# Last attention of a five-stage graph kernel: the rows of exponentials are multiplied by their inverse sums before they are turned

## The chip, the cores and the metric

One core of one Trainium2 chip runs the whole program. The metric is the device time of one execution in microseconds (us); the program before took 2907.39 us, the median of 3 runs (2906.47 to 2909.19). PE is TensorE, PEld its weight load, ACT is ScalarE, DVE is VectorE, POOL is GpSimd, SP is SyncE.

## The reference

64 graphs of 128 nodes with 384 features go through four layers: a masked attention of 12 heads, two rounds of a gated graph layer, a third graph layer, and a last attention of 12 heads. Each layer's input is normalised, cut at zero, and its output added to the features. Only the last attention matters here. For a graph with features `h` (128 x 384) and a matrix `encoding_bias` (128 x 128) that all heads share:

```python
q = (x @ Wq.T).reshape(B, N, NUM_HEADS, HEAD)      # 12 heads of 32
k = (x @ Wk.T).reshape(B, N, NUM_HEADS, HEAD)
v = (x @ Wv.T + bv).reshape(B, N, NUM_HEADS, HEAD)
a = jnp.einsum('bnhd,bmhd->bhnm', q, k) * SCALE + encoding_bias[:, None, :, :]
pad_mask = jnp.all(a == 0, axis=-1)
a = jnp.where(pad_mask[..., None], -jnp.inf, a)
a = jnp.nan_to_num(jax.nn.softmax(a, axis=-1))     # rows that are all zero give zeros
o = jnp.einsum('bhnm,bmhd->bnhd', a, v).reshape(B, N, HIDDEN)
return o @ Wo.T + bo
```

## The kernel before

Four graphs form a quad; there are 16 quads and 64 graphs. Each layer is a phase in which every engine runs its own instruction stream in order; semaphores tie the streams together. A phase is cut in iterations `j`, one per quad, and each iteration in 16 slots `n`. Every engine goes through the same slots, and a plan (a dictionary of slot numbers for the four graphs of a quad) says in which slot an engine issues which step. A slot number of 16 or more lies in the next iteration. In iteration `j` PE projects quad `j` to q, k and v, while the attention of quad `j-1` (and the end of that of `j-2`) and the turning of `h` of quad `j+1` lie between the pieces. Iterations 2 to 13 are a hardware loop whose body holds two of them, so that the loop's edge comes every second quad. In the last two iterations there is nothing left to project.

The projections of a quad are 10 tiles of 3 pieces, 9 matmuls each: six tiles q and k (128x512), four tiles v (128x384). `load` in the plan says how the 30 pieces are spread over the slots.

The last attention of a graph `g`, in the order of its steps, with the function and the slot (of graph 0; each next graph is 4 later):

- `scores` (PE, slot 0, L670): 12 heads q times k into the PSUM tile `ps_r`. It waits until both halves of the turned exponentials of graph `g-2` have been copied from the same tile.
- `bias_scores` (DVE, slot 0, L877): adds the bias, 128x1536, from PSUM to the SBUF tile `sc`, of which there are two.
- `row_maxima` (DVE, slot 1, L883): negated maxima, 12 per row, to `nm`.
- `halve` (POOL, slot 1, L1045): sums the rows of `sc` in seven passes of half the length each (`fold`), to find rows that are all zero.
- `shift_empty` (DVE, slot 3, L891, L894, L899): three passes on 12 numbers a row, which turn maximum and sum into the shift of the exponential; for an empty row it is -200, so that its exponentials vanish.
- `exponentials` (ACT, slots 3, 4, 5, L804): 12 instructions in three pieces, in place in `sc`, with the sum of each row as a second output.
- `turn_probs` (PE, slot 6, L704): 12 transposes back into `ps_r`, the unscaled exponentials. Each half of them is copied to `pt`, the first by ACT (L816), the second by DVE (L918).
- `invert_sums` (DVE, slot 7, L930, L932): clamp and reciprocal of the sums.
- `values` (PE, slot 8, L721, L729): 12 products with v give the unscaled output, turned, in `ps_o`. A second set of 12 products spreads the inverse of each row over 32 partitions, in a bank of the projections (`BANK["inverse", g]`).
- `divide_turned` (DVE, slot 9, L950, L955): copies the inverses from PSUM, multiplies the output by them.
- `take_oT_hi` (ACT, slot 10, L824) and `take_oT_lo` (POOL, slot 10, L1062): high and low part of the scaled output.
- `project_out` (PE, slot 14, L755 to L757): 9 matmuls with Wo; `take_y` (DVE, slot 15, L978) adds them to the features, to which POOL has added `bo` (L1083).

The other work on the same engines is the normalisation of the next quad (statistics L379 and moments L121 to L388 on DVE, `norm_rstd` on POOL at slot 4, `norm_apply` on ACT L411), the turning of `h` (PE L426) with its high half on ACT (L443) and its low half on DVE (L451), and the copies of the projections (q and k by ACT, L793; v by DVE, L909).

Of the kernel before, what the change touches and what calls it, by code (L numbers as in the profile page):

```python
# [33 lines left out]
G = 4  # L34
# [6 lines left out]
def due(value):  # L41
# [27 lines left out]
LAYER3_PLAN = dict(ATTENTION_PLAN, halve=[1, 5, 9, 13], invert=[7, 11, 15, 19], oT=[10, 14, 18, 22],  # L69
                   out=[14, 18, 22, 26], y=[15, 19, 23, 27], load=[15, 12, 16, 32])  # L70
# [425 lines left out]
def attention_phase(nc, ctx, name, quads, consts, x_in, x_out, adj, weights, m0, first, bv, bo=None, bq=None, bk=None,  # L496
# [24 lines left out]
    oT = [sb(f"oT{i}", [P, C, P], F32) for i in range(2)]  # L521
    bv_rows = sb("bv_rows", [P, D], F32)
    rows = [(bv_rows, bv)]
    if masked:
# [8 lines left out]
        shifts = nm  # L533
        out_rows = [sb(f"out_rows{i}", [P, D], F32) for i in range(2)]
        rows_ready = sem("rows_ready")
    else:
        pad = sb("pad", [P, HPC, C], F32)
        sums = [sb(f"sums{i}", [P, HPC, C], F32) for i in range(2)]
        shifts = [sb(f"shift{i}", [P, HPC, C], F32) for i in range(2)]
        bo_rows = sb("bo_rows", [P, D], F32)  # L540
        rows.append((bo_rows, bo))
        oT_hi, oT_lo = sb("oT_hi", [P, C, P], F32R), sb("oT_lo", [P, C, P], F32R)
        pad_step, shift_ready, sums_kept, oT_ready = (
            sem(n) for n in ("pad_step", "shift_ready", "sums_kept", "oT_ready"))
        inv = sb("inv", [P, D], F32)
        xb_done, oT_hi_done, oT_lo_done, inverse_turned, inverse_taken = (
            sem(n) for n in ("xb_done", "oT_hi_done", "oT_lo_done", "inverse_turned", "inverse_taken"))
# [7 lines left out]
    o_taken, y_made = sem("o_taken"), sem("y_made")  # L555
# [18 lines left out]
    starts = []  # L574
    for n in range(SLOTS):
        if not masked:
            starts += [("inverse", back, g) for back, g in due_in(n, PLAN["values"])]
        starts += [("tile", 0, k // C) for k in pieces(n) if k % C == 0]
    BANK = {(kind, i): ph.ps_proj[r % 2] for r, (kind, _, i) in enumerate(starts)}

    def wait_bank(pe, j, kind, i):


        r = [(k, at) for k, _, at in starts].index((kind, i))
        while True:
            r -= 2
            if r < 0:
                r, j = r + len(starts), j - 1
            last, back, at = starts[r]
            if isinstance(j, int) and j < 0:  # L590
                return
            if last == "inverse" and real(j - 1 - back):
                pe.wait_ge(inverse_taken, G * (j - 1 - back) + at + 1)
                return
            if last == "tile" and real(j):
                if at < 2 * C:
                    pe.wait_ge(qk_taken, 2 * C * j + at + 1)
                else:
                    pe.wait_ge(v_taken, G * j + at - 2 * C + 1)
                return  # L600
# [52 lines left out]
    def _(pe):  # L653
# [20 lines left out]
        def project(j, par, k):  # L674
# [9 lines left out]
            if c == 0:  # L684
                wait_bank(pe, j, "tile", t)
            bank = BANK["tile", t]
# [7 lines left out]
        def turn_probs(q, g):  # L694
# [12 lines left out]
        def values(j, q, par, g):  # L707

# [7 lines left out]
            if due(e):  # L716
                pe.wait_ge(rows_ready if masked else oT_ready, e)
# [6 lines left out]
            if not masked:  # L724
# [17 lines left out]
        def project_out(q, g):  # L742
# [11 lines left out]
            for c in range(C):  # L754
                mm(out, oT_hi[:, c, :], ph.w_hi[3][:, c, :], start=(c == 0), stop=False)  # L755
                mm(out, oT_hi[:, c, :], ph.w_lo[3][:, c, :], start=False, stop=False)  # L756
                last = mm(out, oT_lo[:, c, :], ph.w_hi[3][:, c, :], start=False, stop=(c == C - 1))  # L757
            last.then_inc(y_made, 1)

        def iteration(j, par):  # L760
            for n in range(SLOTS):
                for back, g in due_in(n, PLAN["scores"]):
                    scores(j - 1 - back, (par + 1 + back) % 2, g)
                for back, g in due_in(n, PLAN["values"]):
                    values(j, j - 1 - back, (par + 1 + back) % 2, g)
# [15 lines left out]
    def _(act):  # L781

        def take_qk(j, par, t):
# [9 lines left out]
            nc.scalar.activation(dst[:, oc, :], BANK["tile", t][:], ACT.Identity, bias=b,  # L793
                                 scale=q_scale if t % 2 == 0 else 1.0).then_inc(qk_taken, 1)

        def exponentials(q, g, p):
# [21 lines left out]
        def take_oT_hi(q, g):  # L818
            if not real(q):
                return  # L820
            act.wait_ge(oT_ready, G * q + g + 1)
            if due(G * q + g):
                act.wait_ge(y_made, G * q + g)
            nc.scalar.activation(oT_hi[:], oT[g % 2][:], ACT.Identity).then_inc(oT_hi_done, 1)  # L824

        def iteration(j, par):
            if masked and isinstance(j, int) and j == 0:
                act.wait_ge(bs_ready, 1)
            for n in range(SLOTS):
# [8 lines left out]
                if not masked:  # L838
                    for back, g in due_in(n, PLAN["oT"]):
# [1244 lines left out]
```

## Time and profile before

| | us |
|---|---|
| median of 3 runs | 2907.39 |
| the profiled execution | 2902.61 |
| its span, first to last instruction | 2900.8 |
| span of the last attention's own loads to the end, about | 2090 to 2900.8 |
| PE busy over the span | 2639.1 (91%) |
| DVE busy | 2127.4 (73%) |
| ACT busy | 1578.0 (54%) |
| POOL busy | 1437.2 (50%) |

The rows shown further down are of this one profiled execution. A line of the timeline gives start, duration, engine, line, operation, tiles written and read, and in square brackets how long the engine had been idle and what released it. Matmuls are pipelined and overlap, so the spacing of their starts says more than their durations. A quad is taken from the start of one score matmul to that four graphs later.

### The profile page before, as it was taken

To read this page: it belongs to the slowest core of one execution; us is meant where nothing else is said; L and a number is where in the kernel's file an instruction comes from. 1 tells how busy PE (TensorE), PEld (TensorE's weight loads), DVE (VectorE), ACT (ScalarE), POOL (GpSimd) and SP (SyncE) were. 2 spreads that over 40 slices of the span, in tenths; PEclk is the share of its full clock that TensorE was granted. 3 is DMA by queue.
4 is the path that set the end of the run, shared out by engine and by line. 5 is a ranking of instruction groups with operands and counts; after the bars stand their busy time and mean duration, and the time that the engine had idled before them with its cause. 6 is when DMAs were issued, how large, how long until landed. Compare 5 with 4: busy or idle time off the path is not lost. (4 is left out here: it accounts for less than half of the span.)

```text
span 2900.8 us, 64723 instructions
## 1 busy us (share of the span) xinstructions
PE 2639.1 (91%) x20928; PEld 2297.9 (79%) x20928; DVE 2127.4 (73%) x4994; ACT 1578.0 (54%) x4413; POOL 1437.2 (50%) x1789
## 2 busy tenths in 40 slices
PE   7999999879999978999995999999589988988997
PEld 5888888768888867989984988888377777777776
DVE  5888878747888874777876788877667766777765
ACT  5888887745445442544443334343256666666665
POOL 2666666733434340545543245454445555555554
PEclk9999999979999988999996999999699999999998
DMA  2111111121121213233233111112200101010100
GB/s 93 52 51 51 51 51 51 54 90 52 64 76 51 82 45 106 73 108 106 75 126 116 36 56 65 61 52 70 92 18 27 52 27 52 26 52 27 52 16 34
DMA packets 147041, 176.95 MB, mean 61 GB/s; under 512 B 5824, under 2 KB 146880, under 8 KB 146880
## 3 DMA queue, kind: packets, MB, share of 16 engines
q1 hardware_dynamic: 146880, 174.74, 18.5%
q8 instruction: 109, 1.79, 0.3%
q14 instruction: 52, 0.43, 0.0%
HBM read 111.81 MB, written 62.91 MB: 60 GB/s over the span
## 5 line engine op out<-in xcount | busy, mean ns | idle before, releaser
L1045 POOL TENSOR_TENSOR l_fold<-l_fold 128x384 f32<-128x384 f32 (+5 forms) x768 | 358.1, 466 | 60.2
L475 PE MATMUL l_ps_proj<-w_hi,l_hT_hi 128*128 128x384 f32 x960 | 363.0, 378 | 23.5 <-DVE l_v L909 11.8
L1045 POOL TENSOR_TENSOR l_fold<-l_sc 128x768 f32<-128x768 f32 x128 | 235.2, 1838 | 279.3 <-DVE l_sc L877 166.9
L477 PE MATMUL l_ps_proj<-w_hi,l_hT_lo 128*128 128x384 f32 x960 | 323.5, 337 | 0.0
L476 PE MATMUL l_ps_proj<-w_lo,l_hT_hi 128*128 128x384 f32 x960 | 323.3, 337 | 0.0
L804 ACT ACTIVATE l_sc<-l_sc,l_shift 128x128 f32<-128x128 f32 x768 | 296.7, 391 | 13.0 <-DVE l_shift L899 13.0
L466 PE MATMUL l_ps_proj<-l_hT_hi,w_hi 128*128 128x512 f32 x576 | 248.3, 431 | 21.0 <-ACT l_qT L793 15.6
L704 PE MATMUL l_ps_r<-ident,l_sc 128*128 128x128 f32 x1536 | 198.6, 281 | 57.9 <-ACT l_sc L804 50.0
L704 PEld LDWEIGHTS l_ps_r<-ident,l_sc 128*128 128x128 f32 x1536 | 176.7, 144 | 80.3 <-issue 59.4
L804 ACT ACTIVATE l_sc<-l_sc,l_nm 128x128 f32<-128x128 f32 x768 | 239.0, 394 | 0.5 <-DVE l_nm L883 0.4
L468 PE MATMUL l_ps_proj<-l_hT_hi,w_lo 128*128 128x512 f32 x576 | 229.2, 398 | 0.0
L467 PE MATMUL l_ps_proj<-l_hT_lo,w_hi 128*128 128x512 f32 x576 | 228.6, 397 | 0.0
L475 PEld LDWEIGHTS l_ps_proj<-w_hi,l_hT_hi 128*128 128x128 f32 x960 | 181.1, 189 | 55.4 <-DVE l_v L909 17.2
L883 DVE TENSOR_REDUCE l_nm<-l_sc 128x12 f32<-128x1536 f32 x128 | 223.0, 1742 | 0.1
L451 DVE SCALAR_TENSOR_TENSOR l_hT_lo<-l_ps_t,l_hT_hi 128x384 fp32r<-128x384 f32 x186 | 103.1, 555 | 152.4 <-ACT l_hT_hi L443 92.3
L816 ACT ACTIVATE l_pt<-l_ps_r 128x768 f32<-128x768 f32 x192 | 149.1, 810 | 99.2 <-PE l_ps_r L704 98.5
L476 PEld LDWEIGHTS l_ps_proj<-w_lo,l_hT_hi 128*128 128x128 f32 x960 | 181.5, 189 | 8.5
L477 PEld LDWEIGHTS l_ps_proj<-w_hi,l_hT_lo 128*128 128x128 f32 x960 | 180.5, 188 | 0.0
L466 PEld LDWEIGHTS l_ps_proj<-l_hT_hi,w_hi 128*128 128x128 f32 x576 | 110.0, 191 | 65.5 <-ACT l_qT L793 25.9
L443 ACT ACTIVATE l_hT_hi<-l_ps_t 128x384 fp32r<-128x384 f32 x186 | 90.3, 485 | 121.0 <-PE l_ps_t L426 119.7
L877 DVE TENSOR_TENSOR l_sc<-l_ps_r,l_adj 128x1536 f32<-128x1536 f32 x64 | 112.2, 1753 | 57.1 <-PE l_ps_r L670 57.1
L804 ACT ACTIVATION_READ_ACCUMULATOR l_sc<-l_sc,l_shift 128x1 f32 x768 | 146.1, 190 | 0.8 <-issue 0.8
(285 smaller groups left out, 7859.7 us busy)
## 6 DMA issues: line engine op xcount, KB each, us to landing
l_x<-mid SPq DMA_DIRECT2D x32, 768.0 KB, 4.6
mid<-l_x SPq DMA_DIRECT2D x30, 768.0 KB, 3.9
l_x<-in_x_dram SPq DMA_DIRECT2D x16, 768.0 KB, 4.7
l_adj<-in_adj_dram SPq DMA_DIRECT2D x48, 256.0 KB, 4.6
l1a_x<-mid SPq DMA_DIRECT2D x16, 768.0 KB, 6.8
l1b_x<-mid SPq DMA_DIRECT2D x16, 768.0 KB, 6.7
h_mid<-l1a_cs SPq DMA_DIRECT2D x15, 768.0 KB, 4.7
mid<-l1b_x SPq DMA_DIRECT2D x15, 768.0 KB, 7.8
```

The source lines that it names most:

```text
L466: mm(bank[:], hi, self.hT_hi[par][:, c, :], start=(c == 0), stop=False)
L467: mm(bank[:], hi, self.hT_lo[par][:, c, :], start=False, stop=False)
L468: return mm(bank[:], lo, self.hT_hi[par][:, c, :], start=False, stop=(c == C - 1))
L475: mm(out, hi, self.w_hi[m][:, c, :], start=(c == 0), stop=False)
L476: mm(out, hi, self.w_lo[m][:, c, :], start=False, stop=False)
L477: return mm(out, lo, self.w_hi[m][:, c, :], start=False, stop=(c == C - 1))
L704: last = nc.tensor.transpose(square[:, i, c, :], sc[g % 2][:, i, c, :], ph.ident[:])
L804: last = nc.scalar.activation(sc[g % 2][:, i, c, :], sc[g % 2][:, i, c, :], ACT.Exp, bias=shifts[g % 2][:, i, c:c + 1], **row_sum)
L816: nc.scalar.activation(half(pt[g % 2], k), half(square, k), ACT.Identity).then_inc(pt_taken[k], 1)
L877: nc.vector.tensor_tensor(sc[g % 2][:], square, over(over(b, C, 1), HPC, 1), ALU.add).then_inc(scores_taken, 1)
L883: nc.vector.tensor_reduce(nm[g % 2][:], sc[g % 2][:], AX.X, ALU.max, negate=True).then_inc(negmax_done, 1)
L1045: nc.gpsimd.tensor_tensor(fold[:, :, :, 0:n], wide[:, :, :, 0:n], wide[:, :, :, n:2 * n], ALU.add)\
```

## The change

The softmax is finished before the turning: `sc` is multiplied in place by the inverse sum of its row, heads of index 0 and 1 of each group by DVE (`half(sc, 0)`), those of index 2 and 3 by POOL (`half(sc, 1)`), each over 128x768 elements. The products that spread the inverses, the copy of them and the multiplication of the output are dropped. ACT takes the high part of the output straight from PSUM and DVE the low part (it was POOL's). The exponential is shifted by the plain maximum and starts once the first fold has read `sc`; the other six folds come two slots later, and an empty row now gets the inverse zero. The plan is shifted: exponentials in four pieces from slot 2, inverses and scaling at slot 6, turning at 7, values at 9, output's parts at 10; the pieces of projection are spread anew. `oT_hi` and `oT_lo` have two buffers. The first attention keeps its instructions and their order.

```diff
-LAYER3_PLAN = dict(ATTENTION_PLAN, halve=[1, 5, 9, 13], invert=[7, 11, 15, 19], oT=[10, 14, 18, 22],
-                   out=[14, 18, 22, 26], y=[15, 19, 23, 27], load=[15, 12, 16, 32])
+LAYER3_PLAN = dict(ATTENTION_PLAN, exp=[2, 6, 10, 14], exp_pieces=4, halve=[1, 5, 9, 13], halve_on=[3, 7, 11, 15],
+                   invert=[6, 10, 14, 18], scale=[6, 10, 14, 18], turn=[7, 11, 15, 19], pt=[7, 11, 15, 19],
+                   values=[9, 13, 17, 21], o=[10, 14, 18, 22], out=[14, 18, 22, 26], y=[15, 19, 23, 27],
+                   load=[15, 15, 9, 10])
...
@@ turn_probs
             pe.wait_ge(scores_taken, min(e + 2, GRAPHS) if isinstance(q, int) else e + 2)
-            pe.wait_ge(exp_done, e + 1)
+            if masked:
+                pe.wait_ge(exp_done, e + 1)
             for k in range(2):
+                if not masked:
+                    pe.wait_ge(scaled[k], e + 1)
                 for i in (2 * k, 2 * k + 1):
...
@@ values
             if due(e):
-                pe.wait_ge(rows_ready if masked else oT_ready, e)
+                pe.wait_ge(rows_ready if masked else oT_lo_done, e)
...
-            if not masked:
-                pe.wait_ge(rc_ready, e + 1)
-                wait_bank(pe, j, "inverse", g)
-                for c in range(C):
-                    for i in range(HPC):
-                        last = nc.tensor.matmul(BANK["inverse", g][HD * i:HD * (i + 1), c * P:(c + 1) * P],
-                                                over(rc[:, i, c], HD, 1), ph.ident[:], start=True, stop=True)
-                last.then_inc(inverse_turned, 1)
...
@@ exponentials
             if p == 0:
-                act.wait_ge(negmax_done if masked else shift_ready, G * q + g + 1)
+                act.wait_ge(negmax_done, G * q + g + 1)
+                if not masked:
+                    act.wait_ge(folded, FOLDS * (G * q + g) + 1)
...
-                                            bias=shifts[g % 2][:, i, c:c + 1], **row_sum)
+                                            bias=nm[g % 2][:, i, c:c + 1], **row_sum)
...
+        def take_o_hi(q, g):
...
+            act.wait_ge(pv_done, e + 1)
+            if due(e - 1):
+                act.wait_ge(y_made, e - 1)
+            nc.scalar.activation(oT_hi[g % 2][:], chunks(ps_o), ACT.Identity).then_inc(oT_hi_done, 1)
...
@@ invert_sums, on DVE
+            dve.wait_ge(folded, FOLDS * (e + 1))
...
+            nc.vector.tensor_scalar(pad[:], nm[g % 2][:], 0.0, 1.0, ALU.is_equal, ALU.mult).then_inc(pad_step, 1)
+            dve.wait_ge(pad_step, 2 * e + 1)
+            nc.vector.scalar_tensor_tensor(out=pad[:], in0=totals[g % 2][:], scalar=0.0, in1=pad[:], op0=ALU.is_equal,
+                                           op1=ALU.mult).then_inc(pad_step, 1)
+            dve.wait_ge(exp_done, e + 1)
+            nc.vector.reciprocal(inv[:], sums[g % 2][:]).then_inc(inv_done, 1)
+            dve.wait_ge(pad_step, 2 * e + 2)
+            dve.wait_ge(inv_done, e + 1)
+            if due(e):
+                dve.wait_ge(scaled[1], e)
+            nc.vector.scalar_tensor_tensor(out=rc[:], in0=pad[:], scalar=0.0, in1=inv[:], op0=ALU.is_equal, op1=ALU.mult)\
+                .then_inc(rc_ready, 1)
+
+        def scale_probs(q, g):
+            if not real(q):
+                return
+            dve.wait_ge(rc_ready, G * q + g + 1)
+            probs = half(sc[g % 2], 0)
+            nc.vector.tensor_tensor(probs, probs, over(half(rc, 0), P, 3), ALU.mult).then_inc(scaled[0], 1)
...
+        def take_o_lo(q, g):
...
+            dve.wait_ge(oT_hi_done, e + 1)
             if due(e - 1):
...
+                dve.wait_ge(y_made, e - 1)
+            nc.vector.tensor_tensor(oT_lo[g % 2][:], chunks(ps_o), oT_hi[g % 2][:].bitcast(F32), ALU.subtract)\
+                .then_inc(oT_lo_done, 1)
...
@@ on POOL: halve takes the steps it does, and
+        def scale_probs(q, g):
+            if not real(q):
+                return
+            pool.wait_ge(rc_ready, G * q + g + 1)
+            probs = half(sc[g % 2], 1)
+            nc.gpsimd.tensor_tensor(probs, probs, over(half(rc, 1), P, 3), ALU.mult).then_inc(scaled[1], 1)
...
                 for back, g in due_in(n, PLAN["halve"]):
-                    halve(j - 1 - back, g)
+                    halve(j - 1 - back, g, range(FOLDS if masked else 1))
...
+                    for back, g in due_in(n, PLAN["scale"]):
+                        scale_probs(j - 1 - back, g)
+                    for back, g in due_in(n, PLAN["halve_on"]):
+                        halve(j - 1 - back, g, range(1, FOLDS))
-                    if real(j) and n in (2, 6, 10, 14):
+                    if real(j) and n in (0, 4, 8, 12):
```

## Rows read from the trace of the kernel before

**Rows 1.** Busy time by stretch: a steady quad and the end (columns in the first line).
```profile
core 0: us, PE busy (x) PEld busy (x) DVE busy (x) ACT busy (x) POOL busy (x), PEclk, DMA share, GB/s
2288.05:2334.86 46.81, 43.26 (x475) 36.51 (x474) 34.06 (x63) 30.96 (x120) 27.30 (x39) 1.00 0.12 41
...
2837.80:2900.80 63.00, 42.48 (x527) 37.23 (x525) 35.33 (x63) 30.92 (x132) 26.60 (x39) 0.85 0.07 26
```

**Rows 2.** Waits in that quad: us in total, times, longest.
```profile
PE l_ps_r L704 <- ACT l_sc L804: 1.8, 2, 1.1
```

**Rows 3.** Timeline of PE: start, us, engine, line, operation.
```profile
2281.58 1.53 PE L704 MATMUL l_ps_r<-ident,l_sc 128*128 128x128 f32 x12 [0.56 <-ACT l_sc L804]
...
2285.21 0.39 PE L466 MATMUL l_ps_proj<-l_hT_hi,w_hi 128*128 128x512 f32 x1
...
2285.90 0.39 PE L466 MATMUL l_ps_proj<-l_hT_hi,w_hi 128*128 128x512 f32 x1
...
2288.05 0.95 PE L670 MATMUL l_ps_r<-l_kT,l_qT 32*128 32x128 f32 x24
...
2289.61 0.84 PE L729 MATMUL l_ps_proj<-ident,l_rc 128*32 128x128 f32 x24
2290.38 0.50 PE L466 MATMUL l_ps_proj<-l_hT_hi,w_hi 128*128 128x512 f32 x1
```

**Rows 4.** Timeline of DVE, a graph from its weighing on.
```profile
2276.40 1.76 DVE L877 TENSOR_TENSOR l_sc<-l_ps_r,l_adj 128x1536 f32<-128x1536 f32 x1 [1.04 <-PE l_ps_r L670]
...
2278.75 0.17 DVE L388 TENSOR_SCALAR l_ve<-l_var 128x4 f32<-128x4 f32 x1
...
2279.95 1.74 DVE L883 TENSOR_REDUCE l_nm<-l_sc 128x12 f32<-128x1536 f32 x1
2283.15 0.96 DVE L918 COPY l_pt<-l_ps_r 128x768 f32<-128x768 f32 x1 [1.45 <-PE l_ps_r L704]
...
2286.26 0.85 DVE L930 TENSOR_SCALAR l_rc<-l_sums 128x12 f32<-128x12 f32 x1
...
2289.07 1.76 DVE L877 TENSOR_TENSOR l_sc<-l_ps_r,l_adj 128x1536 f32<-128x1536 f32 x1 [1.69 <-PE l_ps_r L670]
```

**Rows 5.** Timeline of POOL over the same time.
```profile
2280.33 1.82 POOL L1045 TENSOR_TENSOR l_fold<-l_sc 128x768 f32<-128x768 f32 x1
...
2286.07 1.01 POOL L1062 TENSOR_TENSOR l_oT_lo<-l_oT,l_oT_hi 128x384 fp32r<-128x384 f32 x1 [0.70 <-ACT l_oT_hi L824]
...
2290.91 1.84 POOL L1045 TENSOR_TENSOR l_fold<-l_sc 128x768 f32<-128x768 f32 x1 [2.85 <-DVE l_sc L877]
```

**Rows 6.** Timeline at 2058; line L168: ns min/median/max.
```profile
2057.89 1.67 DVE L168 TENSOR_TENSOR w_lo<-w_raw,w_hi 128x1152 fp32r<-128x1152 f32 x1 [0.87 <-ACT w_hi L162]
2058.31 2.11 POOL L1976 TENSOR_TENSOR l_cs<-l_cs,l_gamma_rows 128x384 f32<-128x384 f32 x1
...
L168 DVE TENSOR_TENSOR w_lo<-w_raw,w_hi x15: 1357/1359/2148, 12.7 to 2069.3; 128x1152 fp32r<-128x1152 f32 x15
```

**Rows 7.** Groups of ACT in the quad: busy us, mean ns, idle before.
```profile
L804 ACT ACTIVATE l_sc<-l_sc,l_shift 128x128 f32<-128x128 f32 x48 | 18.6, 392 | 0.0
...
L411 ACT ACTIVATE l_hn<-l_x,l_shift,l_rstd 128x384 f32 x4 | 2.8, 699 | 0.0
...
L443 ACT ACTIVATE l_hT_hi<-l_ps_t 128x384 fp32r<-128x384 f32 x4 | 1.9, 481 | 1.9 <-PE l_ps_t L426 1.9
```

**Rows 8.** Timeline of PE and DVE in the last quad.
```profile
2841.23 0.95 PE L670 MATMUL l_ps_r<-l_kT,l_qT 32*128 32x128 f32 x24
...
2846.75 0.95 DVE L918 COPY l_pt<-l_ps_r 128x768 f32<-128x768 f32 x1
...
2847.84 0.95 PE L670 MATMUL l_ps_r<-l_kT,l_qT 32*128 32x128 f32 x24 [0.18 <-DVE l_pt L918]
...
2866.31 1.50 PE L704 MATMUL l_ps_r<-ident,l_sc 128*128 128x128 f32 x12 [2.88 <-ACT l_sc L804]
...
2869.31 0.95 PE L670 MATMUL l_ps_r<-l_kT,l_qT 32*128 32x128 f32 x24
...
2874.76 2.65 PE L704 MATMUL l_ps_r<-ident,l_sc 128*128 128x128 f32 x12 [3.06 <-ACT l_sc L804]
```

More of the change, by code:

```diff
@@ L572, in attention_phase, with wait_bank @@
     TAKE = [[t for t in range(TILES) if C * t + C - 1 in pieces(n)] for n in range(SLOTS)]
-    starts = []
-    for n in range(SLOTS):
-        if not masked:
[L577 to L600, printed above, removed]
+    def wait_bank(pe, j, t):
+        if t < 2 and due(G * (j - 1) + 3 + t):
+            pe.wait_ge(v_taken, G * (j - 1) + 3 + t)
+        elif 2 <= t < 2 * C + 2:
+            pe.wait_ge(qk_taken, 2 * C * j + t - 1)
+        elif t >= 2 * C + 2:
+            pe.wait_ge(v_taken, G * j + t - 2 * C - 1)
     def outs_before(slot):
@@ L764, in iteration @@
                 for back, g in due_in(n, PLAN["values"]):
-                    values(j, j - 1 - back, (par + 1 + back) % 2, g)
+                    values(j - 1 - back, (par + 1 + back) % 2, g)
                 for back, g in due_in(n, PLAN["turn"]):
@@ L838, in iteration @@
                 if not masked:
-                    for back, g in due_in(n, PLAN["oT"]):
-                        take_oT_hi(j - 1 - back, g)
+                    for back, g in due_in(n, PLAN["o"]):
+                        take_o_hi(j - 1 - back, g)
                 for t in TAKE[n]:
@@ L1011, in iteration @@
                         take_probs(j - 1 - back, g, 1)
-                    for back, g in due_in(n, PLAN["exp"]):
-                        shift_empty(j - 1 - back, g)
                     for back, g in due_in(n, PLAN["y"]):
@@ L1017, in iteration @@
                     invert_sums(j - 1 - back, g)
+                if not masked:
+                    for back, g in due_in(n, PLAN["scale"]):
+                        scale_probs(j - 1 - back, g)
+                    for back, g in due_in(n, PLAN["o"]):
+                        take_o_lo(j - 1 - back, g)
                 for t in TAKE[n]:
@@ L1031, in _, with halve @@
     def _(pool):
-        def halve(q, g):
+        def halve(q, g, steps):
             if not real(q):
@@ L1037, in halve @@
             e = G * q + g
-            pool.wait_ge(exp_done if masked else scores_taken, e + 1)
-            if due(e):
-                pool.wait_ge(rc_ready if masked else shift_ready, e)
-            n, wide = P // 2, sc[g % 2]
-            for k in range(FOLDS):
-                if k > 0:
-                    pool.wait_ge(folded, FOLDS * e + k)
-                nc.gpsimd.tensor_tensor(fold[:, :, :, 0:n], wide[:, :, :, 0:n], wide[:, :, :, n:2 * n], ALU.add)\
-                    .then_inc(folded, 1)
-                n, wide = n // 2, fold
+            for k in steps:
+                n, wide = P >> k + 1, sc[g % 2] if k == 0 else fold
+                out = fold[:, :, :, 0:n]
+                if k == 0:
+                    pool.wait_ge(exp_done if masked else scores_taken, e + 1)
+                if k == 0 and masked and due(e):
+                    pool.wait_ge(rc_ready, e)
+                if not masked and k == FOLDS - 1:
+                    out = totals[g % 2][:].unsqueeze(3)
+                    if due(e - 1):
+                        pool.wait_ge(rc_ready, e - 1)
+                if due(FOLDS * e + k):
+                    pool.wait_ge(folded, FOLDS * e + k)
+                nc.gpsimd.tensor_tensor(out, wide[:, :, :, 0:n], wide[:, :, :, n:2 * n], ALU.add).then_inc(folded, 1)
+        def scale_probs(q, g):
+            if not real(q):
+                return
+            pool.wait_ge(rc_ready, G * q + g + 1)
+            probs = half(sc[g % 2], 1)
+            nc.gpsimd.tensor_tensor(probs, probs, over(half(rc, 1), P, 3), ALU.mult).then_inc(scaled[1], 1)
         def add_rows(q, g):
```

85 lines of the change are left out of this document (22 added, 63 removed).

## The prediction

> **What bounds the kernel now.** I read the timeline by the starts of the score matmuls, then the busy time of one steady quad, its waits, and single engines in it. Only the last attention changes. A quad without a loop edge runs 46.81 us (2288.05 to 2334.86) with PE modelled busy for 43.26, DVE 34.06, ACT 30.96 and POOL 27.30 [rows 1]: PE is the bound, and of its 3.6 us of idle 1.8 stand ahead of the turning of the exponentials, on ACT's last exponential [rows 2]. So the change takes work from the right engine. Whether this shows depends on the chain that takes PE's place, which I walk below.
>
> **What is removed.** After the values products, 24 records fill the inverse rows: from 2289.61 to the next projection at 2290.38, 0.77 us of PE per graph [rows 3], 3.1 us per quad. DVE loses the copy of the inverse and the product with it, and gains the low half of the output, itself one pass over 128x384 from PSUM: one pass less. POOL loses the low half, 1.01 us [rows 5]. The exponentials no longer wait for POOL's seven folds, only for the first, so ACT's last exponential stops being what PE waits for: between DVE's weighing of a graph and the use of its sums there is now more than one graph's period for 12 exponentials. One takes 392 ns [rows 7], twelve 4.7 us, and the other work of ACT in that time is some 4 us.
>
> **What is added.** The multiplication over half the rows, 128x768 from SBUF with an inverse repeated along the row, once on DVE and once on POOL. DVE: the weighing is 1.76 us for 1536 elements [rows 4], and the copy of 768 is 0.96 [rows 4], so 0.96 us. From below: half the weighing, 0.88. POOL: the first fold, two inputs and 768 outputs, takes 1.82 to 1.84 us [rows 5]; I take 1.83, between 1.0 (the half-size pass, which it cannot undercut) and 2.1. They depend on the same semaphore and would start together. But the trace shows such passes not running side by side. DVE's tiny pass on 12 elements at 2286.26 took 0.85 us and ended with POOL's pass of 2286.07 to 2287.08 [rows 4, 5]. In the other direction, DVE's pass with both inputs in SBUF began at 2057.89 and took 1.67 us where the least of its 15 took 1.36; POOL's pass that was issued behind it, at 2058.31, took 2.11 us [rows 6] where its kind of that size takes about 1.0: it ended 1.0 us after DVE's. DVE sees its own semaphore about as early as POOL or earlier (POOL starts 0.08 after DVE's weighing ends [rows 4, 5]), so I let DVE go first: POOL's half ends 0.96 + 0.1 + 1.83 = 2.9 us after the inverses instead of 1.9.
>
> The Trainium skill (SBUF — State Buffer, Who interferes with whom) states that a VectorE instruction with two SBUF inputs contends with a GpSimd instruction that reads SBUF, and that whoever issues first has the shared ports for the whole instruction while the other fully blocks. By that rule the two halves add up, by a reading in which both engines have their own way they lie side by side; the trace agrees with the rule in the rows just named, and a sum without it stands below as a rival.
>
> **The new chain.** DVE works in order: weigh(g), maxima(g), then the inverses of g-1, its half of g-1, and a slot later the copy of the turned rows of g-1. The scores of g+1 need that copy, and the next weighing needs those scores. So one period of a graph is at least, counted from the start W of the weighing:
> - First fold on POOL: 1.76 + 0.08 + 1.83 = 3.67. The maxima end earlier, at 1.67 + 1.74 = 3.41 [rows 4], but the pass on pad behind them reads and writes SBUF and has to wait for the fold, as the 0.85 above did. (If it does not, 0.3 less.)
> - Two pad passes, reciprocal, product: four small passes, 0.64 together by DVE's 0.16 to 0.2 steps, end at 4.31.
> - DVE's half, from 4.35 to 5.31; POOL's half to 7.2.
> - Second half of the turning: 0.15 to start; twelve take 1.57 from start to the copy (2281.58 to 2283.15 [rows 3, 4]), so six about 0.95: the copy starts at 8.3, ends at 9.25.
> - Copy to scores 0.14 (2846.75 + 0.95 to 2847.84 [rows 8]), scores to weighing 1.02 (2288.05 to 2289.07 [rows 3, 4]): next W at 10.4.
> PE does not lengthen it: behind the turning it has two pieces of projection at 0.69 (2285.21 to 2285.90 [rows 3]), as long as the copy. Four graphs: 41.6 us. What stands in DVE's queue within the chain is not alike in the four graphs of a quad:
> - Graph 0: the statistics pass behind the copy, +0.2.
> - Graph 1: the moments come between weighing and maxima, and POOL does rstd ahead of the fold. Before, the fold ended at 2280.33 + 1.82 = 2282.15, 5.75 after the weighing's start at 2276.40 [rows 4, 5]. The order of these is unchanged, so 5.75 for 3.67: +2.1.
> - Graph 2: the low half of hT comes ahead of the inverses and waits for ACT's high half, 0.48 [rows 7], which stands behind the last three exponentials, a projection's copy and a normalising pass of 0.70 [rows 7]. ACT started these exponentials late because of graph 1's fold. I get DVE's pass at W + 4.95 and the inverses at 5.4: +1.9; from below 0.5, if ACT is ready.
> - Graph 3: two takings of v and one low half ahead of the inverses, about 0.48 each, and a third v and low half between copy and weighing: +1.8; from below 1.4.
> Sum: four times 10.41 is 41.6, and 6.0: 47.7 (unrounded) against 46.8. +0.9 in each of the 15 quads that project and attend: +13. PE then idles some 8 us in a quad: its 3.1 are given back as waiting. The loop's edge (every second quad) costs PE what it did.
>
> **The ends.** The last quad has no projections; its scores start at 2841.23 to 2869.31, and the span ends 31.5 us later [rows 8]. New: three periods, 31.2 for 28.1. After the last scores: weighing at 1.0, first exponential at 4.8, 12 of them with two copies of ACT between to 10.6, inverses and both halves to 14.2, turning and copy to 16.3, values 17.7, high and low half 19.3, the nine output products and their addition 23, and 2.3 to the end as now: 25.3 for 31.5, since the seven folds and the chain of four passes behind the values are gone. Together -3. The first quad: its pipeline fills by the same chain; 0, within 2.
>
> Sum: +13 - 3 = +10. The profiled execution took 2902.61 us (span 2900.8 and 1.8 around it), which gives 2913; the median of the runs shown is 4.8 above it, 2907.39, and I forecast on it: **2918 us**.
>
> **Rivals.**
> - *Shorter waits in the chain* (0.20). Same mechanism, but ACT is ready in graphs 2 and 3: 1.4 + 0.4 less, 45.9 per quad, -0.9 x 15 - 3 = -17: 2890. For it: ACT is busy for 31 of 47 us. Against: its queue is in order and graph 1's fold is late anyway.
> - *The halves overlap after all* (0.10), PE is the bound again. 1.05 less in each graph and 2.0 in graph 1's pad, near 42 us per quad, above PE's 43.26 - 3.1 = 40.2 of busy time. -4.5 x 15 - 6 = -74: 2834. Against it: rows 4 to 6.
> - *POOL gets in first* (0.15), the slower side. Then DVE's half ends after POOL's: 0.04 + 1.83 + 0.96 = 2.9 before the first half can be turned, and the second follows 0.6 later: +0.67 in 64 graphs, +43 on the forecast: 2961. It decides if POOL reads the semaphore earlier than DVE. For it: both wait for one event.
> - *The clock falls in the new waits* (0.08). After an idle of 3.06 us twelve transposes took 2.65 us, after one of 2.88 they took 1.50 [rows 8]; the granted clock was 0.85 in the last 63 us, 1.00 in the steady quad [rows 1]. My waits are 1.2 to 1.5 each, two in a graph with six transposes between them. If they run together, 1.1 more per graph in part of the graphs: +50, 2968.
> - *The change does no more than its PE part* (0.05): -3.1 x 15 and -6: 2855.
> The forecast itself has 0.42, with a range of its own from 2903 to 2935.
>
> **How the numbers follow.** About 0.2% (6 us) is what a measurement of this kernel can tell from none. Faster: 0.20 + 0.10 + 0.05 and 0.02 of the forecast, 0.37; same 0.13, all of the forecast's; slower: the remaining 0.27 of it and 0.23, 0.50. For 8 in 10 the range runs from 2862 (leaves out the overlap and the bare PE part) to 2965 (leaves out most of the clock case).
>
> **What would show it.** Right: PE idle of over 1 us ahead of the second six transposes in nearly every graph, released by POOL's multiplication; that multiplication at 2.7 to 2.9 us where it starts beside DVE's; POOL fold ahead of the pad passes; score starts some 10.7, 12.5, 12.3 and 12.2 apart. Wrong: both halves at their bare 0.96 and 1.83 from one start; or DVE's half at 2.8 (POOL first); or PE near full with 42 us quads; or a granted clock under 0.95 in the steady stage.

## The result and the profile after

The changed kernel took 2891.34 us (median of 5 runs, 2888.85 to 2895.49), the kernel before in the same series 2909.19 (2906.47 to 2918.66): a ratio of 0.9942, interval [0.9931, 0.9954]. It is 0.6% faster where 2918 us, 0.4% slower, was forecast. The time lies in the range, the sign is wrong. The profiled executions had spans of 2889.6 and 2900.8 us, 11.2 apart; this is the sum to be explained.

Of the changed kernel, first the page's busy shares and its row on the instruction queue, the queue that brings the engines' programs (packets, MB, share of the DMA engines):

```profile
PE 2611.2 (90%) x19392; PEld 2248.1 (78%) x19392; DVE 2162.0 (75%) x4930; ACT 1577.3 (55%) x4413; POOL 1516.6 (52%) x1789
...
q8 instruction: 60, 0.98, 0.1%
```

then busy time by stretch (four graphs of the loop, the quad scored in iteration 15, the end; columns as in [rows 1]), the waits of PE from 2100 to 2838 us (us in total, times, longest), and the group of POOL's multiplication (ns min/median/max of its 64 instructions):

```profile
2277.15:2324.98 47.83, 41.91 (x380) 33.57 (x379) 36.68 (x60) 31.00 (x120) 32.45 (x39) 1.00 0.12 38
2793.39:2834.30 40.91, 39.48 (x367) 32.71 (x367) 29.67 (x44) 28.82 (x120) 30.28 (x34) 1.00 0.06 21
2834.30:2889.60 55.30, 34.44 (x363) 27.97 (x363) 34.25 (x53) 25.93 (x111) 29.85 (x37) 0.88 0.08 29
...
PE l_ps_r L686 <- DVE l_sc L908: 26.1, 16, 3.9
PE l_ps_t L728 <- issue: 20.9, 26, 0.9
PE l_ps_r L686 <- POOL l_sc L1034: 17.4, 44, 0.5
PE l_ps_t L428 <- DVE l_x L950: 14.9, 27, 0.6
...
PE l_ps_r L649 <- issue: 1.4, 5, 0.3
...
L1034 POOL TENSOR_TENSOR l_sc<-l_sc,l_rc x64: 2241/2243/2250, 2138.0 to 2877.2; 128x768 f32<-128x768 f32 x64
```

The first stretch answers to the steady quad of [rows 1]: PE has fallen to 41.9 of 47.8 us (43.3 of 46.8 before). The chain sets the pace, and in the way it was drawn: PE waits no more for ACT's last exponential [rows 2] but for the two halves of the multiplication. POOL's half takes 2.24 us in every graph beside DVE's 0.96. (The 20.9 us ahead of L728 are called "issue", a time for which the profile names no releaser; but nearly all of these waits end 0.06 to 0.1 us after DVE's low half of the turned `h`, for which `project_out` waits.)

Counted from score matmul to score matmul (L670 before, L649 now), a quad in the loop has these four gaps:

| | graph 0 | graph 1 | graph 2 | graph 3 | quad |
|---|---|---|---|---|---|
| before | 10.3 | 12.7 | 12.0 | 11.7 | 46.7 to 46.8 |
| predicted | 10.7 | 12.5 | 12.3 | 12.2 | 47.7 |
| after | 10.1 or 10.4 | 12.8 | 12.4 | 12.2 | 47.5 to 47.8 |

So the steady quad was right. The 21 us between the forecast's +10 and the measured -11.2 lie elsewhere. The loop does two quads in a pass, and between its passes the kernel before lost time which the changed one does not. The first line is the kernel before, the second its waits of PE on the same instruction, the third its instruction queue:

```profile
2265.06 0.95 PE L670 MATMUL l_ps_r<-l_kT,l_qT 32*128 32x128 f32 x24 [2.44 <-issue]
...
PE l_ps_r L670 <- issue: 13.7, 5, 3.0
...
q8 instruction: 109, 1.79, 0.3%
```

and this the same place in the changed kernel:

```profile
2267.08 0.95 PE L649 MATMUL l_ps_r<-l_kT,l_qT 32*128 32x128 f32 x24 [0.28 <-issue]
```

"issue" is an idle time in which PE waited for nothing that the profile shows: 2.4 to 3.0 us at each of the five edges, 13.7 in all, now 1.4. The instruction queue shows 109 packets before, 60 after. Behind two of the five edges the clock fell too: the gap that follows is 11.90 and 12.98 us for 10.32, with a granted clock of 0.86 and 0.78.

The balance of the spans, before to after: the first score starts 1.24 earlier; the first quad takes 45.82 for 44.25, +1.57; the 12 quads of the loop 576.46 for 579.12, -2.66; the quad behind the loop -0.16; the next, scored in iteration 15, 40.91 for 45.35, -4.44; from the last quad's first score to the end 55.30 for 59.57, -4.27. Sum: -11.2. The quad scored in iteration 15, in the kernel before:

```profile
2795.88:2841.23 45.35, 41.83 (x464) 35.03 (x463) 30.16 (x49) 27.42 (x111) 25.86 (x37) 1.00 0.05 19
```

The loop's -2.66 is two things. Quads free of an edge make 12 x 46.75 = 561.0 before and 6 x 47.54 + 6 x 47.83 = 572.2 after, so +11.2 from the chain; what is left is 18.1 before and 4.2 after, -13.9. The 18.1 is the 13.7 of idle time and some 4 of the lower clock behind two edges. Of the 4.2, 1.7 lies at no edge but in the loop's first quad (graph 1 takes 14.12 there).

### The profile page after: what moved, and what is told of

Read it like the earlier page. It is cut to its first block and busy times, and to the rows that moved or that the text cites. A ratio compares the mean times of both kernels' runs of the same rounds, so it can differ in the third digit from the quotient of the medians.

```text
span 2889.6 us, 61662 instructions
## 1 busy us (share of the span) xinstructions
PE 2611.2 (90%) x19392; PEld 2248.1 (78%) x19392; DVE 2162.0 (75%) x4930; ACT 1577.3 (55%) x4413; POOL 1516.6 (52%) x1789
## 5 line engine op out<-in xcount | busy, mean ns | idle before, releaser
L779 ACT ACTIVATE l_sc<-l_sc,l_nm 128x128 f32<-128x128 f32 x1536 | 536.3, 392 | 47.3 <-POOL l_fold L1027 41.1
L1027 POOL TENSOR_TENSOR l_fold<-l_fold 128x384 f32<-128x384 f32 (+4 forms) x704 | 344.9, 490 | 51.6 <-issue 1.4
L686 PE MATMUL l_ps_r<-ident,l_sc 128*128 128x128 f32 x1536 | 208.5, 282 | 74.6 <-DVE l_sc L908 36.5
L1034 POOL TENSOR_TENSOR l_sc<-l_sc,l_rc 128x768 f32<-128x768 f32 x64 | 143.6, 2243 | 88.2 <-DVE l_rc L900 88.2
L428 PE MATMUL l_ps_t<-ident,l_hn 128*128 128x128 f32 x558 | 94.5, 279 | 71.4 <-ACT l_hn L413 52.7
L399 POOL TENSOR_TENSOR l_rstd<-l_ve,neg_half 128x4 f32<-128x4 f32 x48 | 48.8, 1016 | 188.4 <-DVE l_ve L390 188.4
```

The costliest lines, as they stand in the source:

```text
L1027: nc.gpsimd.tensor_tensor(out, wide[:, :, :, 0:n], wide[:, :, :, n:2 * n], ALU.add).then_inc(folded, 1)
L1034: nc.gpsimd.tensor_tensor(probs, probs, over(half(rc, 1), P, 3), ALU.mult).then_inc(scaled[1], 1)
```

## Experiments

Ratios are to the kernel before, from runs of the same series.

**1. Is the edge a matter of how long PE's program is?** The changed kernel, with its 12 values products issued twice: the loop's body has as many PE instructions again as before the change.

```diff
-            for c in range(C):
+            for _ in range(1 if masked else 2):
+              for c in range(C):
```

> The changed kernel, with the 12 products of exponentials and values issued twice in the last attention (same result): 24 more records of PE per graph, 0.68 us, as many as the inverse products had. Theory (length): before, the body of PE's loop was too long to be kept, was fetched anew at each loop edge (109 packets in the instruction queue, 60 after), and PE stood still for 2.4 to 3.0 us at each of six edges; the changed kernel lost that with the 24 records. Then here the stalls and the packets come back: near 105 packets, 2.4 to 3.0 us idle ahead of the scores at each edge, steady quads without an edge unchanged near 48.0 (the 0.68 lies in PE's waits), +15 us, 2906. Rival (waits): the stall vanished because PE now waits for VectorE and GpSimd often enough for its fetching to keep ahead. Those waits stay here, so the edges stay at 0.3 us, and the time rises by 0 to 5, 2891 to 2896.

Measured: 2938.2 us, ratio 1.0119 [1.0102, 1.0136]. Its page and its waits of PE (same columns as above; the window of the waits is 2260 to 2760):

```profile
q8 instruction: 109, 1.79, 0.3%
...
PE l_ps_r L649 <- issue: 12.5, 5, 3.8
```

109 packets again, and the idle time is back at all five edges. Quads free of an edge take 49.3 and 49.8, so 12 of them make 594; the loop took 615.3, and the 21 left over answer to the 18.1 of the kernel before (behind three of the five edges the next gap is 12.6 to 13.0 for 10.5, at a granted clock near 0.8). The rest of the added time, +1.7 to 2.0 in every quad, is that PE's products stand in the chain of three graphs out of four (gaps of 11.0, 13.07 and 12.85 for 10.35, 12.42 and 12.20). The expectation had put that at nothing, which is why 2906 was too low.

**2. The same from the other side.** The kernel before without its 12 inverse products, and without their turn in the two banks of the projections; the copy of the inverse reads the values' bank in their place, so the output is not divided by the sums.

```diff
-            if not masked:
-                pe.wait_ge(rc_ready, e + 1)
...
-                        last = nc.tensor.matmul(BANK["inverse", g][HD * i:HD * (i + 1), c * P:(c + 1) * P],
-                                                over(rc[:, i, c], HD, 1), ph.ident[:], start=True, stop=True)
-                last.then_inc(inverse_turned, 1)
```

> The kernel before without the 12 products that spread the inverse sums (their PE instructions alone; VectorE keeps its copy, now of the output tile, and its product, so that the output is not divided by the sums). Theory (length): packets near 60, no idle of over 0.5 us at the loop edges, and the PE-bound quads get shorter by 0.77 per graph less what ACT and VectorE take back, 1.5 to 3 us: 2909 - 15 - 15 x 2.2 = 2861 us (2850 to 2872). Rival (waits): PE is still the busy engine here, so the stalls of 2.4 to 3.0 us at the edges stay: 2876.

Measured: 2887.97 us, ratio 0.9943 [0.9926, 0.9959]: 60 packets, no idle time at the edges (the gap there is 11.0), as the theory has it. But by the theory it should have taken 2861 us, 27 less. Some 16 of these are found in graph 2, whose gap is 12.65 in the first quad of the loop and 14.2 in ten of the next eleven. Even where the clock holds, 12.64 is 0.7 more than the 11.96 of the kernel before, some 10 us in all; why was not traced. Timeline of PE there, and busy time with the granted clock (1.00 is 2.4 GHz, 0.50 the lower level of 1.2):

```profile
2341.21 2.41 PE L702 MATMUL l_ps_r<-ident,l_sc 128*128 128x128 f32 x12 [2.47 <-ACT l_sc L794]
...
2320.00:2345.00 25.00, 20.91 (x181) 17.06 (x180) 17.24 (x35) 17.32 (x62) 14.69 (x23) 0.93 0.00 0
```

Twelve transposes take 2.41 us instead of 1.5, behind an idle time of 2.47. PE was relieved, had to wait longer for ACT, and then in most quads ran at a lower clock (in two, behind the same wait of 2.49, it did not).

**3. A step or a slope?** The values products twice in graphs 0 and 1 of a quad alone, and in 0, 1 and 2.

```diff
-            for c in range(C):
+            for _ in range(1 if masked or g >= 2 else 2):
+              for c in range(C):
```

> The changed kernel with its 12 values products issued twice in graphs 0 and 1 of a quad alone (same output, 96 more PE records in the loop's body of two quads). Counted by records, the body then has 758 + 48 matmuls... per two quads 758 + 48 = 806 and as many weight loads, 1611, between the changed kernel's 1515 (60 packets of the instruction queue, 0.3 us idle at an edge) and the 1897 of the kernel before (109 packets, 2.4 to 3.0 us). Theory (a step: the body either stays with the engine as a whole or is fetched anew as a whole on each pass): 60 packets and 0.3 us still, or 109 and 2.4 us or more, nothing between; 1611 is nearer to the short body, so I expect 60, and a time some 6 us over the changed kernel's for the products. Rival (each stretch beyond a point is fetched by itself, so packets and idle time grow with the length): some 72 packets and 0.9 us at an edge.

> The same with the values products twice in graphs 0, 1 and 2 of a quad (the same output): some 830 matmuls and as many weight loads per two quads, 1659 records, if one set of 12 products adds 24 records in a pair of quads, or 1803 if it adds 96 as the removal of the inverse products did (1897 - 1515 = 382 for 8 sets). Theory (a step): packets either 60 or 109, idle time at an edge either 0.3 or 2.4 us and more; here I lean to the short side, 60. Rival (growth with the length): between 72 and 97 packets and 0.9 to 2 us at an edge.

The counts of records in these two expectations are off: doubling the values of one graph in every quad adds 48 matmuls and 48 loads to two quads. The measured counts stand in the windows of two quads, each kernel's row in this order: changed kernel, 2 of 4, 3 of 4, kernel before.

```profile
2314.62:2410.46 95.84, 84.07 (x758) 67.21 (x757) 73.30 (x118) 62.03 (x236) 64.43 (x77) 1.00 0.12 38
```

```profile
2373.44:2471.90 98.46, 86.68 (x852) 69.83 (x853) 73.50 (x118) 62.05 (x237) 64.39 (x76) 1.00 0.11 37
...
q8 instruction: 62, 1.02, 0.1%
```

```profile
2375.85:2475.42 99.57, 87.91 (x901) 71.12 (x901) 73.45 (x118) 61.99 (x237) 64.39 (x76) 1.00 0.11 37
...
q8 instruction: 63, 1.03, 0.1%
...
PE l_ps_r L649 <- issue: 1.5, 5, 0.4
```

```profile
2311.79:2409.72 97.93, 88.08 (x949) 74.28 (x948) 68.41 (x127) 61.94 (x236) 54.59 (x77) 0.98 0.12 39
```

| records in the body | 1515 | 1705 | 1802 | 1897 |
|---|---|---|---|---|
| packets | 60 | 62 | 63 | 109 |
| idle at five edges, us | 1.4 | 1.4 | 1.5 | 13.7 |

It is a step between 1802 and 1897 records of matmuls and loads, not a slope. (One run of each, 2919.84 and 2928.49 us beside 2905.92 of the kernel before. The added products cost 28 and 37 us over the changed kernel, not 6: they lengthen the gaps of graphs 2 and 3 by 0.65 us each, with 3 of 4 also that of graph 0, and in some quads graph 1 goes from 12.8 to 14.1 or more.)

What the step is: the packets are of 16 KB (1.79 MB in 109), and the trace tells when they move. The instruction queue of the kernel before, from 2260 to 2740 us, while the loop runs:

```profile
q8 instruction: 45, 0.74, 0.6%
```

That is 9 packets in each full pass of two quads. The changed kernel has none in the same window: no packet of instructions moves from 2245 to 2747 us. So the loop's body either stays with the engine over all passes or is fetched anew as a whole in each.

The Trainium skill (Runtime: NRT & Kernel Launch, Instruction fetch mechanics) states that TensorE's instruction memory holds 2048 instructions, that it is filled in 16 KiB blocks of 256, and that a taken branch whose target is not in the current window of two such blocks must wait for a fetch. The first two fit the runs: 8 blocks of 256 are 2048, and 1897 records with the branches and other control instructions of PE's program beside them can come to that while 1802 do not. The count of those others was not measured, so that the memory's size is the step is likely and not shown. The window of two blocks does not agree, and the measurement decides: the changed kernel's body of 1515 records is longer than 512 instructions, and its back edge fetched nothing.

**4. Who waits at the shared port?** POOL's half waits for DVE's half instead of for the inverses.

```diff
-            pool.wait_ge(rc_ready, G * q + g + 1)
+            pool.wait_ge(scaled[0], G * q + g + 1)
```

> The changed kernel, with GpSimd's half of the scaling waiting for VectorE's half. In the changed kernel both start within 0.05 us, VectorE's takes 0.957 us and GpSimd's 2.243, in all 64. Theory (one after the other): GpSimd's 2.24 holds 0.96 of standing still behind VectorE, its bare time is 1.3; here it starts 1.0 later, takes 1.3 us, and the time is unchanged within 5 us. Rival (side by side): 2.24 is its bare time, VectorE's half does not hold it; here it starts 1.0 us later and still takes 2.24, each graph gets about 0.9 us longer, +50 us, 2941.

Measured: 2913.46 us, ratio 1.0031 [1.0020, 1.0041].

```profile
L1034 POOL TENSOR_TENSOR l_sc<-l_sc,l_rc x64: 1468/1469/1472, 2141.4 to 2899.9; 128x768 f32<-128x768 f32 x64
...
2290.99 0.88 PE L686 MATMUL l_ps_r<-ident,l_sc 128*128 128x128 f32 x6 [1.47 <-DVE l_sc L908]
2292.53 1.54 PE L686 MATMUL l_ps_r<-ident,l_sc 128*128 128x128 f32 x6 [0.67 <-POOL l_sc L1034]
...
2292.53:2296.29 3.76, 3.75 (x13) 3.00 (x13) 1.42 (x2) 1.10 (x4) 3.37 (x7) 0.55 0.00 0
```

Alone, POOL's pass takes 1.47 us; the 2.24 beside DVE's 0.96 is 0.77 of standing still and 1.47 of work. The two do follow one another, DVE first. But the time was expected unchanged within 5 us and rose by 22. A gap grows by 0.2, as the end of POOL's half moves from 2.32 to 2.54 us behind the inverses. The rest is mostly graph 1 of every second quad of the loop, 14.67: behind idle times of 1.47 and 0.67 the granted clock is 0.55, near the 1.2 GHz level, and the same six transposes take 1.54 us for 0.88.

**5. DVE scales both halves.**

```diff
-            probs = half(sc[g % 2], 0)
-            nc.vector.tensor_tensor(probs, probs, over(half(rc, 0), P, 3), ALU.mult).then_inc(scaled[0], 1)
+            for k in range(2):
+                probs = half(sc[g % 2], k)
+                nc.vector.tensor_tensor(probs, probs, over(half(rc, k), P, 3), ALU.mult).then_inc(scaled[k], 1)
```

> The changed kernel, with both halves of the scaling on VectorE, one after the other; GpSimd scales nothing. Theory (the chain weigh, maxima, inverses, scaling, turning, copy sets the period): the second half is ready 1.84 us after the inverses instead of 2.29, 0.4 us less in a graph's period where that wait is the last, against 0.88 us more of VectorE in its queue, most of it in its idle time ahead of the copy (1.83 us): -0.3 x 64, 2872 us. Rival (VectorE's queue is the bound, or PE's second wait for the addition of the output is): 2891 to 2915.

Measured: 2915.2 us, ratio 1.0037 [1.0023, 1.0051]. The gaps are 10.7, 15.1 or 13.55, 12.1, 12.15. Graph 2 gains 0.3 as the theory had it; graphs 0 and 1 get 0.3 to 0.7 longer, as the rival (DVE's queue) had it, and the 15.1 is again a granted clock under 1 (0.86 in 2285 to 2297, behind an idle time of 2.22). Half and half is the better cut here.

**6. What makes graph 1 long?** GpSimd's addition of bo to the rows (L1066) stands ahead of graph 1's first fold. DVE's and POOL's timelines in the changed kernel:

```profile
2325.99 1.76 DVE L853 TENSOR_TENSOR l_sc<-l_ps_r,l_adj 128x1536 f32<-128x1536 f32 x1
...
2330.09 0.94 DVE L890 TENSOR_SCALAR l_pad<-l_nm 128x12 f32<-128x12 f32 x1
2331.07 1.77 DVE L892 SCALAR_TENSOR_TENSOR l_pad<-l_totals,l_pad 128x12 f32<-128x12 f32 x1
...
2333.07 0.17 DVE L900 SCALAR_TENSOR_TENSOR l_rc<-l_pad,l_inv 128x12 f32<-128x12 f32 x1
2333.27 0.96 DVE L908 TENSOR_TENSOR l_sc<-l_sc,l_rc 128x768 f32<-128x768 f32 x1
...
2329.99 1.01 POOL L1066 TENSOR_TENSOR l_x<-l_x,l_bo_rows 128x384 f32 x1
2330.96 1.85 POOL L1027 TENSOR_TENSOR l_fold<-l_sc 128x768 f32<-128x768 f32 x1
...
2333.32 2.24 POOL L1034 TENSOR_TENSOR l_sc<-l_sc,l_rc 128x768 f32<-128x768 f32 x1 [0.51 <-DVE l_rc L900]
```

The fold ends 6.8 us after the weighing began, not 5.75. Two passes over 12 elements, which take 0.33 and 0.17 in the graph before, take 0.94 and 1.77: one ends with POOL's addition, the other with its fold (the first reads a single tile in SBUF, so it is not the two-input case alone that is held). Moved by two half-steps:

```diff
-                    if real(j) and n in (0, 4, 8, 12):
+                    if real(j) and n in (2, 6, 10, 14):
```

> The changed kernel, with GpSimd's addition of bo back in slots 2, 6, 10, 14 instead of 0, 4, 8, 12. In graph 1 of each quad it stands ahead of the first fold, the fold ends 6.8 us after the weighing's start instead of the 5.75 of the kernel before, and VectorE's two passes on pad stand still behind both (0.94 and 1.77 us for 12 elements). Theory (shared way into SBUF, chain by VectorE): the fold and with it the inverses come 1.0 us earlier in graph 1, nothing else changes: -1.0 x 15, ratio to before 0.989 where the changed kernel has 0.994. Rival (PE or ScalarE binds in graph 1): no change, 0.994.

Measured: 2881.24 us, ratio 0.9912 [0.9896, 0.9929]. Graph 1's gap falls from 12.83 to 12.0 (12.08) in every quad.

The other cure is to let DVE find the pads two half-steps earlier, behind the fold of their own graph:

```diff
-            nc.vector.tensor_scalar(pad[:], nm[g % 2][:], 0.0, 1.0, ALU.is_equal, ALU.mult).then_inc(pad_step, 1)
...
+                    for back, g in due_in(n, [slot - 2 for slot in PLAN["invert"]]):
+                        find_pads(j - 1 - back, g)
```

> The changed kernel, with the two passes on pad issued two slots earlier, ahead of the next weighing, where GpSimd's folds have just ended. Theory: they are no longer held by the first fold, but VectorE's half of the scaling, also with two inputs in SBUF, now is in graph 1: it starts at the fold's end instead of 0.5 later. -0.5 in graph 1, -0.2 to 0 in the others: -8 to -12 us, ratio 0.990 to 0.9915. Rival (the hold is of no weight since the exponentials or PE are late): within 3 us of the changed kernel, 0.9935 to 0.995.

Measured: 2886.99 us, ratio 0.9928 [0.9911, 0.9944]. Less than expected. In the loop graph 1's gap is 12.5 to 12.6, those of graphs 2 and 3 get 0.2 to 0.3 shorter, and twice graph 1 took 14.1.

**7. The new wait for DVE's y.** PE's transposes of h wait 0.56 us for the y that DVE adds behind its copy, 27 times (L428 <- L950 above). DVE does y first:

```diff
-                    for back, g in due_in(n, PLAN["pt"]):
-                        take_probs(j - 1 - back, g, 1)
                     for back, g in due_in(n, PLAN["y"]):
                         take_y(j - 1 - back, g)
+                    for back, g in due_in(n, PLAN["pt"]):
+                        take_probs(j - 1 - back, g, 1)
```

> The changed kernel, with VectorE's addition of the projected output ahead of its copy of the turned exponentials in the same slot. In the changed kernel PE waits 0.56 us ahead of the turning of h for that addition (27 times, 14.9 us), and the scores of the next graph come behind the turning. Theory: this wait is in the chain of graphs 2 and 3; it goes, and the addition falls in VectorE's idle time ahead of the copy: -0.5 in two graphs of each quad, -15 us, ratio 0.989. Rival (the copy itself is what the scores wait for): 0.994.

Measured: 2878.98 us, ratio 0.9902 [0.9885, 0.9918]. The wait is gone and graphs 2 and 3 fall from 12.42 and 12.20 to 11.67 and 11.46. For four quads of the loop the quad is 46.3; from the fifth on graph 1 takes 14.15 to 14.4:

```profile
2422.80 0.85 PE L686 MATMUL l_ps_r<-ident,l_sc 128*128 128x128 f32 x6 [1.49 <-DVE l_sc L908]
2424.04 1.10 PE L686 MATMUL l_ps_r<-ident,l_sc 128*128 128x128 f32 x6 [0.40 <-POOL l_sc L1034]
...
2416.00:2422.80 6.80, 5.31 (x46) 4.30 (x45) 6.42 (x14) 3.88 (x15) 5.10 (x5) 1.00 0.00 0
2422.80:2426.00 3.20, 2.80 (x15) 2.37 (x16) 1.84 (x3) 2.55 (x9) 3.04 (x4) 0.77 0.00 0
2426.00:2434.00 8.00, 7.37 (x70) 5.17 (x69) 4.01 (x4) 6.07 (x21) 3.62 (x6) 0.88 0.00 0
```

The clock is 1.00 up to an idle time of 1.49, then 0.77 and 0.88. Yet the length of that idle time does not decide it alone: it is 1.40 to 1.49 in the first four quads too, and 1.5 in the changed kernel, and there the same six transposes take 0.85 to 0.88 us at 1.00.

**8. All three together.**

> The last three edits together. If each takes its piece of the same chain, they add up: graph 1 -1.4, graphs 2 and 3 -0.5 to -0.7 each, near -2.7 per quad, -40 us, ratio 0.980; PE is busy for 42 of then 45 us, so it does not stop this. Rival: after the first gain another engine is late, and the sum is no better than the best one, 0.988 to 0.990.

Measured: 2884.73 us, ratio 0.9926 [0.9909, 0.9943]: the rival is right, the gains don't add. The gaps are 10.85, 12.6, 11.4, 11.95, and the first and the last are 0.5 longer than with experiment 7 alone, which points at the early pads in DVE's queue.

**9. bo later and y first, pads left alone.**

> GpSimd adds bo in half-steps 2, 6, 10 and 14 and VectorE adds y ahead of its copy of pt: the two single changes together, the pad passes left where they are. Alone, the first made graph 1 of a quad 0.8 us shorter (12.83 to 12.0), and the second graphs 2 and 3 0.75 and 0.74 us shorter (12.42 to 11.67, 12.20 to 11.46), but made graph 1 longer (14.2 to 14.4), where TensorE idles 1.49 us ahead of the turning and then has granted clocks of 0.77 and 0.88. Theory (three links of one chain, and the idle time in graph 1 is what lowers the clock): with the bo addition out of graph 1 its idle time falls under that of the changed kernel, the clock stays at 1.00, and the gains add: quads of 10.4, 12.0, 11.7 and 11.5 us = 45.6, 1.9 to 2.2 under the changed kernel's 47.5 to 47.9, over some 14 quads: 2891 less 28 = 2863 us, a ratio to the kernel before of 0.984. Rival (the gains don't add, as with all three changes together: VectorE or the clock ends what the chain gave back): quads of 46.5 and more, 2875 to 2885 us, 0.989 to 0.993.

Measured: 2861.02 us (4 runs, 2858.92 to 2864.06), ratio 0.9848 [0.9831, 0.9864], the best of all.

```profile
2396.26:2441.74 45.48, 41.53 (x379) 33.71 (x378) 36.02 (x60) 31.00 (x118) 32.06 (x39) 1.00 0.12 40
...
2415.19 0.84 PE L686 MATMUL l_ps_r<-ident,l_sc 128*128 128x128 f32 x6 [0.69 <-DVE l_sc L908]
2416.43 0.87 PE L686 MATMUL l_ps_r<-ident,l_sc 128*128 128x128 f32 x6 [0.39 <-POOL l_sc L1034]
```

All 12 quads of the loop take 45.5 us (10.36, 12.0, 11.67, 11.46), each gap that of the single change that shortened it. The idle time ahead of graph 1's turning is 0.69 instead of 1.5, and the clock stays at 1.00 in the loop. The time forecast for it was 2863.

## Why the prediction was wrong

- **What bounds.** Right: PE in the steady quad of the kernel before (without the inverse products two of its gaps fall, from 12.7 to 12.0 and from 11.7 to 11.0, experiment 2), and after the change the chain through DVE's and POOL's queues. One sign it named is not there: PE's idle time ahead of the second six transposes is at most 0.5 us and not over 1.
- **The chain, 47.7 per quad.** Right in size, 47.5 to 47.8, +0.9 a quad; the loop's 12 quads gave +11.2 (edges apart). But three of its terms were mis-sized, and that they cancel is luck. POOL's half was taken at the fold's 1.83 for 128x768 and is 1.47 by itself (experiment 4), so it ends 2.32 after the inverses and not 2.9, some 2.3 less in a quad. Graph 1's fold was taken at 5.75 from the weighing's start because "the order of these is unchanged"; it ends at 6.8, since the bo addition comes ahead of it (experiment 6). In graphs 2 and 3 the wait is not only for ACT's high half but also for DVE's y, 0.56 each (experiment 7).
- **The two halves one after the other, DVE first.** Right, in all 64 graphs; "the halves overlap" and "POOL gets in first" never occur. The rule of the Trainium skill (SBUF — State Buffer, Who interferes with whom) that the prediction weighed held: 2.24 beside the other, 1.47 alone. By the two durations POOL's half would end 0.96 + 1.47 = 2.43 after DVE's start; it starts 0.05 later than DVE's and takes 2.24, so it ends at 2.29, 0.14 earlier. The prediction's own example shows the same: POOL's pass of [rows 6] ends 0.86 us after DVE's, and not the 1.0 that was read.
- **"The loop's edge (every second quad) costs PE what it did."** This is the step that turned the sign. It took the idle time at the edge, in the trace as "issue" ahead of L670, for a fixed cost of the loop. It was the price of a body of PE instructions over a step in length, and the 382 records that the change removes from two quads brought it under that step: 13.7 us of idle became 1.4, and with the clock behind the edges it is -13.9 (experiments 1 to 3). Neither the waits of before on L670 nor the instruction queue's row were read for what the removed products might free beside their own time.
- **"+0.9 in each of the 15 quads that project and attend."** The quad scored in iteration 15 lies beside the projections of the last quad, but there is no further quad to prepare: no statistics, no turning of `h`, no low halves in the chain's queues. It takes 40.91 us with PE busy for 39.48 (45.35 and 41.83 before). So the short chain (9.7 to 10.5 a graph) keeps up with PE there, and the relief of PE shows whole: -4.4 where +0.9 was counted. That is 5.3 of the 21 us between the forecast's +10 and the measured -11.2; the edges are 13.9, the ends 1.3, the quad behind the loop (-0.16 for +0.9) 1.1.
- **The ends.** -3 was forecast, -4.3 measured: three periods of 30.5 (31.2 predicted, 28.1 before), and 24.7 behind the last scores (25.3 predicted). The first quad, 0 within 2 in the forecast: +1.57, and its first score 1.24 earlier.
- **The clock falls in the new waits**, a rival with 0.08: in the changed kernel the steady stretch has 1.00, and only one gap of the loop (14.12) shows it. In the neighbours it did cost: experiments 2, 4, 5 and 7 each lost 1.3 to 1.6 us to it in one graph of many quads.
- **"Shorter waits in the chain"**, the rival with 0.20, named 2890 us, 1 us from the result, but by quads of 45.9 us. No quad of the loop took less than 47.5, so the nearness is chance.

Open: what lowers the clock (in experiment 7 it fell only from the fifth quad of the loop on, behind the same idle time), and how many instructions exactly a body may have.

## What to carry to other kernels

Where an engine idles for "issue" at a loop's back edge, look at the instruction queue's packets: dropping or adding a few per cent of the body can make that idle time vanish or appear as a whole, apart from what the instructions themselves take. When an engine ceases to be the bound, walk every queue in the new chain for instructions that merely stand in front (here a bias addition and a residual addition, together worth 1%), and check quads that lack part of the work on their own. Time won on PE or its neighbours can be lost again to PE's clock: one change here lost 1.3 to 1.6 us in each of the loop's last eight quads when made alone, and nothing once a second one had shortened the wait ahead from 1.5 to 0.7. So read the granted clock after each such change; how long a wait may be, these runs do not settle.

## What the runs showed of the hardware

- A loop body of PE with 1802 records has 63 packets of instructions in the run and 0.3 to 0.4 us idle at an edge; one with 1897 has 109, 9 of them in each pass, and 2.4 to 3.0 us (0.8 to 3.8 in experiment 1).
- POOL's multiplication of 128x768 by an operand repeated along the row takes 1.47 us, its fold of two full operands of that size 1.83.
- DVE's passes over 12 elements in SBUF take up to 0.94 and 1.77 us where a POOL pass runs beside them, against 0.17 to 0.33, though they do almost nothing.
- Behind idle times of PE of 1.5 to 2.5 us six transposes took 1.10 to 1.54 us for 0.87, in stretches with granted clocks of 0.55 to 0.86, partly or wholly at the 1.2 GHz level; behind one of 1.5 us they took 0.85 at 1.00 in the loop of the changed kernel.
